# Nystrom attention with a ternary convolutional feed-forward: three meetings of the engines removed, the value weights loaded in halves, and the lower limit of the second ternary weight taken on ScalarE as a sign

## The diff under test

Three of the five meetings go: the one between the third and the first softmax (both sequences) and the one ahead of the feed-forward; waits on single semaphores stand in their place. The output-weight products (`g_bank`) move to PSUM banks 1, 3 and 2, which frees bank 0, and the two halves of the first softmax's first logit block are issued after the third and the sixth of the eight products. The load of Wv is split into two column halves with a semaphore each; the second half of a block's values is computed two blocks later than the first (`LAG2`). In the third softmax of sequence 1 VectorE keeps the first pass of each w2 piece, both pieces of a step in the first two of its four quarters, and ScalarE takes the second pass as `Sign` of the int16, in the quarters 1 and 2. The passes for w1 stay on VectorE.

```diff
@@ sp_program
-        self.barrier(sp, "sp")
+        sp.wait_ge(S["g_ps"], NPAIR)
         self.sp_ln(sp, 1, 0)
...
-        self.barrier(sp, "sp")
+        sp.wait_ge(S["zt_ps"], 2)
...
@@ sp_tern_load, sp_tern_store
-        elif N_DIR + 2 <= k < NPC + 2:
+        elif k < N_DIR + 2:
+            sp.wait_ge(S["wt_sg"], k - 1)
+        elif k < NPC + 2:
...
-        sp.wait_ge(S["wt_dv"], 2 * (k + 1))
+        sp.wait_ge(S["wt_sg"], k + 1)
@@ pe_program
-        for b in range(2, NB + LAG):
+        for b in range(2, NB + LAG2):
             if b < NB + 2:
                 self.pe_xl(pe, b - 2)
                 self.pe_ln_x(pe, 0, b - 2)
-            if b >= LAG:
+                self.pe_ln_q(pe, 0, b - 2)
+            if LAG <= b < NB + LAG:
                 self.pe_v(pe, 0, b - LAG, 0)
-            if b < NB + 2:
-                self.pe_ln_q(pe, 0, b - 2)
-            if b >= LAG:
-                self.pe_v(pe, 0, b - LAG, 1)
+            if b >= LAG2:
+                self.pe_v(pe, 0, b - LAG2, 1)
...
             self.pe_third(pe, s)
-            self.barrier(pe, "pe")
             self.pe_first(pe, s)
-            self.barrier(pe, "pe")
+            if s == 0:
+                self.barrier(pe, "pe")
@@ pe_third
             ins.then_inc(S["g_ps"], 1)
+            if pr in (2, 5):
+                self.pe_logits1(pe, s, 0, pr // 3)
...
-        return self.pp[(0, 1, 3)[pr % 3]]
+        return self.pp[(1, 3, 2)[pr % 3]]
@@ pe_s1_tp
+        if i == 0:
+            pe.wait_ge(S["g_ev0"], 4 * (s + 1))
+            pe.wait_ge(S["g_ev1"], 4 * (s + 1))
@@ pe_ffn
-        pe.wait_ge(S["wt_dv"], 4 * NPC)
+        pe.wait_ge(S["wt_dv"], 3 * NPC)
+        pe.wait_ge(S["wt_sg"], NPC)
+        pe.wait_ge(S["at_ev"], 2 * NSEQ * NB)
@@ new function
+    def act_tern(self, ac, k):
+        S = self.S
+        ti, t8 = self.tern_of(k)[1:]
+        ac.wait_ge(S["wt_dv"], k + 1)
+        ac.activation(t8, ti, AF.Sign, saturate=False).then_inc(S["wt_sg"], 1)
@@ dve_third
                 if s:
-                    self.dve_tern(ve, 2 * pr + n4 // 2, n4 % 2)
+                    if n4 < 2:
+                        self.dve_tern(ve, 2 * pr + n4, 0)
@@ act_program
-        for b in range(1, NB + LAG):
+        for b in range(1, NB + LAG2):
             self.act_z(ac, 0, b - 1)
             self.act_ex(ac, 0, b - 2)
+            self.act_eq(ac, 0, b - 2)
             self.act_q(ac, 0, b - 1)
             self.act_v(ac, 0, b - LAG, 0)
-            self.act_eq(ac, 0, b - 2)
-            self.act_v(ac, 0, b - LAG, 1)
+            self.act_v(ac, 0, b - LAG2, 1)
...
             self.act_third(ac, s)
-            self.barrier(ac, "act")
+            ac.wait_ge(S["inv_st"], 16 * (s + 1))
             self.act_first(ac, s)
-            self.barrier(ac, "act")
+            if s == 0:
+                self.barrier(ac, "act")
@@ act_third
+                if s and n4 in (1, 2):
+                    self.act_tern(ac, 2 * pr + n4 - 1)
@@ gp_program
-        self.gp_weight(gp, "Wv", self.slot[2], "w_v")
+        for half, sem in ((0, "w_v"), (1, "w_v1")):
+            cols = slice(half * 512, half * 512 + 512)
+            gp.dma_start(
+                out=self.slot[2].rearrange("p (k c) -> p k c", k=8)[:, :, cols],
+                in_=self.w_d["Wv"].rearrange("(k p) c -> p k c", p=128)[:, :, cols]
+            ).then_inc(S[sem], 16)
```

More of the change, by code:

```diff
@@ L34 @@
 LAG = 3
+LAG2 = 5
 BF = ml_dtypes.bfloat16
@@ L259, in semaphores @@
         names = """own_dve own_gp bar idb const ones blk
-        w_v w_q w_k w_qt w_o kt_tp kt_cp bdz inv_st inv_ld
+        w_v w_v1 w_q w_k w_qt w_o kt_tp kt_cp bdz inv_st inv_ld
         x_ld0 x_ld1 x_ld2 x_ld3 x_ld4 x_ld5 ln_mv ln_rstd ln_xn ln_z ln_rd ln_q ln_tx ln_tq ln_ex
@@ L269, in semaphores @@
         at_st1
-        wa_ld0 wa_ld1 wa_abs tot_ps wsc wt_ld0 wt_ld1 wt_dv wt_st0 wt_st1
+        wa_ld0 wa_ld1 wa_abs tot_ps wsc wt_ld0 wt_ld1 wt_dv wt_sg wt_st0 wt_st1
         w2_ld xq_ld iv_ld h_ps sm_ps h_ev h_seam h_edge h_a1 h_a3
@@ L344, in sp_program @@
             sp.wait_ge(S["wt_st%d" % i], 16 * (NPC - N_DIR) // 2)
-        sp.wait_ge(S["wt_dv"], 4 * NPC)
+        sp.wait_ge(S["wt_dv"], 3 * NPC)
         for i in range(2):
@@ L407, in sp_tern_load @@
             sp.wait_ge(S["wa_abs"], 2 * NPC - 1 + k)
-        elif N_DIR + 2 <= k < NPC + 2:
+        elif k < N_DIR + 2:
+            sp.wait_ge(S["wt_sg"], k - 1)
+        elif k < NPC + 2:
             sp.wait_ge(S["wt_st%d" % (k % 2)], 16 * ((k - N_DIR) // 2))
         else:
-            sp.wait_ge(S["wt_dv"], 2 * (k - 1))
+            sp.wait_ge(S["wt_dv"], 2 * (k - 1) - NPC)
         sp.dma_start(out=self.stg[k % 2], in_=self.weight_piece((k + NPC) % 32)
@@ L476, in pe_program @@
                 self.pe_ln_x(pe, 0, b - 2)
-            if b >= LAG:
+                self.pe_ln_q(pe, 0, b - 2)
+            if LAG <= b < NB + LAG:
                 self.pe_v(pe, 0, b - LAG, 0)
-            if b < NB + 2:
-                self.pe_ln_q(pe, 0, b - 2)
-            if b >= LAG:
-                self.pe_v(pe, 0, b - LAG, 1)
-            if b >= NB + LAG - NPAIR:
+            if b >= LAG2:
+                self.pe_v(pe, 0, b - LAG2, 1)
+            if NB + LAG - NPAIR <= b < NB + LAG:
                 self.pe_wkt(pe, 0, b - (NB + LAG - NPAIR), 4)
@@ L527, in pe_ln_q, with v_no @@
         ins.then_inc(S["ln_tq"], 1)
+    def v_no(self, s, b, half):
+        if s:
+            return 2 * (NB + b) + half
+        if half:
+            return b + min(b + LAG2 - LAG + 1, NB)
+        return b + max(b - LAG2 + LAG, 0)
     def pe_v(self, pe, s, b, half):
@@ L531, in pe_v @@
         g = s * NB + b
-        n = 2 * g + half
+        n = self.v_no(s, b, half)
         if half == 0:
@@ L535, in pe_v @@
             pe.wait_ge(S["ln_ex"], g + 1)
+        else:
+            pe.wait_ge(S["w_v1"], 16)
         if s:
@@ L769, in pe_third @@
         for pr in range(NPAIR):
-            if pr == 2:
+            if pr == 1:
                 pe.wait_ge(S["a1_ev1"], NPAIR * (s + 1))
+            elif pr == 2:
+                pe.wait_ge(S["a1_ev0"], NPAIR * (s + 1))
             elif pr >= 3:
@@ L824, in pe_first @@
         if s:
-            for i in range(NB + 1):
+            for i in range(1, NB + 1):
                 if i < NB:
@@ L838, in pe_first @@
                 self.pe_ln_x(pe, 1, i - 2)
-            if i < NB:
+            if 1 <= i < NB:
                 self.pe_logits1(pe, s, i, 0)
@@ L1001, in dve_program @@
             self.dve_third(ve, s)
-            self.barrier(ve, "dve")
             self.dve_first(ve, s)
-            self.barrier(ve, "dve")
+            if s == 0:
+                self.barrier(ve, "dve")
         self.dve_ffn(ve)
@@ L1217, in dve_hop, with tern_of @@
                     ins.then_inc(S["p_nx"], 1)
-    def dve_tern(self, ve, k, part):
-        S = self.S
-        w = 1 - k // NPC
+    def tern_of(self, k):
         st = self.stg[k % 2]
@@ L1232, in dve_tern @@
                 "p (h c) -> p h c", h=2)
+        return st2, ti, t8
+    def dve_tern(self, ve, k, part):
+        S = self.S
+        w = 1 - k // NPC
+        st2, ti, t8 = self.tern_of(k)
         if part == 0:
@@ L1237, in dve_tern @@
         else:
-            ve.wait_ge(S["wt_dv"], 2 * k + 1)
+            ve.wait_ge(S["wt_dv"], 2 * k + 1 - NPC)
             ve.tensor_scalar(t8, ti, -1.0, None, ALU.max,
                              saturate=False).then_inc(S["wt_dv"], 1)
+    def act_tern(self, ac, k):
+        S = self.S
+        ti, t8 = self.tern_of(k)[1:]
+        ac.wait_ge(S["wt_dv"], k + 1)
+        ac.activation(t8, ti, AF.Sign, saturate=False).then_inc(S["wt_sg"], 1)
     def dve_third_cp(self, ve, s, pr, q):
@@ L1552, in act_v @@
         if 0 <= b < NB:
-            n = 2 * (s * NB + b) + half
+            n = self.v_no(s, b, half)
             ac.wait_ge(S["v_ps"], n + 1)
@@ L1700, in act_ffn @@
         S = self.S
-        for i in range(2):
-            ac.wait_ge(S["at_st%d" % i], 16 * NB)
         for gt in range(NG):
@@ L1707, in act_ffn @@
                     self.act_out(ac, gt - 1, 0, (2, 3))
+                if gt == 0 and p == 0:
+                    for i in range(2):
+                        ac.wait_ge(S["at_st%d" % i], 16 * NB)
                 if p + 1 < NHP:
@@ L1810, in gp_program @@
             self.gp_weight(gp, "Wo", self.slot[0], "w_o")
-            self.barrier(gp, "gp")
             if s == 0:
@@ L1818, in gp_program @@
                         self.gp_weight(gp, "Wk", self.slot[1], "w_k")
-            self.barrier(gp, "gp")
+                self.barrier(gp, "gp")
         for i in range(2):
```

## The program it belongs to

```python
xn = layernorm(x)                                # over 1024, eps 1e-5
q, k, v = heads(xn@Wq)/8, heads(xn@Wk), heads(xn@Wv)   # 16 heads of 64
q_l, k_l = means of q, k over groups of 32 tokens      # 64 landmarks
s1 = softmax(q @ k_l.T)                          # "first softmax"
s2 = softmax(q_l @ k_l.T)
s3 = softmax(q_l @ k.T)                          # "third softmax"
attn = (s1 @ (pinv(s2, 6 iterations) @ (s3 @ v))) @ Wo + bo
h = bit_linear(xn, w1)             # 1024 -> 4096: activations rounded to int8 range,
h = silu(depthwise_conv3(h))       #   weights to -1/0/+1 by round(w/mean|w|) limited to [-1, 1]
out = x + attn + bit_linear(h, w2) # 4096 -> 1024
```

## The kernel as it stood

| | before |
|---|---|
| median of 3 runs | 1786.68 us |
| profiled execution, its own time | 1784.05 us |
| its span on the slowest core (core 3) | 1782.4 us |
| TensorE busy | 1582.5 us (89%) |
| VectorE busy | 1384.3 us (78%) |
| ScalarE busy | 1093.3 us (61%) |
| DMA, mean rate | 110 GB/s |
| chain that ended last | TensorE 57%, VectorE 19%, issue 11%, DMA 6%, ScalarE 5% |

### One profiled run, no edit

How to read it: one execution, slowest core, us unless ns; L and a number is a source line. 1 busy time by engine, 2 the same in 40 slices (tenths; PEclk the granted TensorE clock), 3 DMA queues, 4 the chain that set the end, 5 groups by cost and what they waited for, 6 DMA issues and landing times.

```text
span 1782.4 us, 30388 instructions; the slowest of 8 cores (1770.1 to 1782.4 us)
## 1 busy us (share of the span) xinstructions
PE 1582.5 (89%) x9900; PEld 789.2 (44%) x9900; DVE 1384.3 (78%) x2038; ACT 1093.3 (61%) x1628; POOL 119.3 (7%) x163
## 2 busy tenths in 40 slices
PE   4887786899977878998739999999999999999998
PEld 2454553444444553444314444444444444444443
DVE  6765557788857887886988889889899898998960
ACT  4764465778741233445767687777777777767751
POOL 2110000000000000000000110101101111011011
PEclk9999989999999999999969999999999999999999
DMA  9925753985236644666800380652907618166063
GB/s 202 198 80 144 204 174 125 217 223 175 90 118 145 141 168 148 201 201 125 102 17 1 63 109 2 105 68 42 113 18 101 72 29 117 27 91 81 11 84 48
DMA packets 61754, 195.25 MB, mean 110 GB/s; under 512 B 6656, under 2 KB 9120, under 8 KB 56224
## 3 DMA queue, kind: packets, MB, share of 16 engines
q0 software_dynamic: 27024, 69.21, 29.9%
q1 hardware_dynamic: 34576, 124.10, 22.6%
HBM read 168.11 MB, written 77.61 MB: 138 GB/s over the span
## 4 chain that ended last, share of the span: by engine, by line
PE 57%; DVE 19%; issue 11%; DMA 6%; ACT 5%; DVEq 1%; ACTq 0%; SPq 0%; POOL 0%; POOLq 0%
PE pp L934 18%; PE pp L893 17%; PE pp L733 4%; PE pp L791 4%; PE pp L817 3%; PE pp L544 3%; DVE rs L1393 2%; DVE rs L1431 2%; DMA xq_sp<-rs 2%; DVE rs L1387 2%; DMA wr<-Wv 1%; DVE rs L1409 1%; DMA wr<-w1T 1%; DMA rs<-x 1%; DVE rs L1357 1%
## 5 line engine op out<-in xcount | busy, mean ns | idle before, releaser
L893 PE MATMUL pp<-rs,wr 128*128 128x512 bf16 x2048 | 484.7, 381 | 22.5 <-DVE rs L1475 11.3
L934 PE MATMUL pp<-wr,ag 128*128 128x512 fp8e4 x2048 | 477.8, 379 | 0.0
L893 PEld LDWEIGHTS pp<-rs,wr 128*128 128x128 fp8e4 x2048 | 198.8, 98 | 261.6 <-issue 29.9
L934 PEld LDWEIGHTS pp<-wr,ag 128*128 128x128 bf16 x2048 | 200.6, 98 | 242.9 <-issue 5.1
L1785 ACT ACTIVATE rs<-rs,cb_sb,cw_sb 128x512 f32<-128x512 f32 x256 | 194.6, 807 | 92.5 <-DVE rs L1409 92.4
L1409 DVE TENSOR_TENSOR rs<-pp,rs 128x1024 f32<-128x1024 f32 x128 | 156.6, 1223 | 81.7 <-PE pp L893 77.6
L1747 ACT ACTIVATE hx<-rs 128x512 f32<-128x512 f32 x256 | 159.2, 628 | 52.7 <-DVE rs L1393 49.4
L1393 DVE SCALAR_TENSOR_TENSOR rs<-rs,cw_sb 128x512 f32<-128x512 f32 x256 | 180.1, 745 | 0.0
L1387 DVE SCALAR_TENSOR_TENSOR rs<-rs,cw_sb 128x512 f32<-128x512 f32 x256 | 179.8, 743 | 0.0
L1718 ACT CAST ag<-rs 128x1024 bf16<-128x1024 int16 x128 | 132.9, 1047 | 71.2 <-DVE rs L1475 62.1
L1475 DVE TENSOR_TENSOR rs<-hx,pp 128x1024 int16<-128x1024 f32 x128 | 145.5, 1215 | 10.6 <-PE pp L928 10.6
(11 more groups left out here) (163 smaller groups left out, 1723.3 us busy)
## 6 DMA issues: line engine op xcount, KB each, us to landing
wr<-w1T SPq DMA_DIRECT2D x32, 1024.0 KB, 6.2
wr<-w2T SPq DMA_DIRECT2D x32, 1024.0 KB, 6.8
rs<-x SPq DMA_DIRECT2D x32, 512.0 KB, 10.5
out<-rs SPq DMA_DIRECT2D x32, 512.0 KB, 2.7
out<-x POOLq DMA_DIRECT2D x8, 2048.0 KB, 26.7
out<-bo POOLq DMA_DIRECT2D x8, 2048.0 KB, 27.4
out<-rs POOLq DMA_DIRECT2D x64, 256.0 KB, 7.8
xq_sp<-rs SPq DMA_DIRECT2D x32, 256.0 KB, 4.5
```

The costliest lines, as they stand in the source:

```text
L893: ins = pe.matmul(pb[4 + 2 * (g % 2) + j], self.w1f[:, kc * DH + hc * 128: kc * DH + hc * 128 + 128], xq[:, kc], start=(kc == 0), stop=(kc ...
L934: return pe.matmul(self.pb[bank], self.h2q[:, hc * TT + tb * 128:hc * TT + tb * 128 + 128], self.w2f[:, hc * D + half * 512: hc * D + half ...
```

## On the chip

Change in run time: -0.29%.

The changed kernel takes 1782.63 us (median of 10 runs) against 1785.07 us of the kernel before beside it: a ratio of 0.9971, 95% interval 0.9957 to 0.9984, about 5 us less. (The medians include runs disturbed by a lower clock on one die; the ratio leaves them out, for both kernels.) The profiled execution took 1778.02 us; its slowest core is core 4.

The account below looks back on a forecast made before the run. The prediction had the feed-forward, over half of the time, keep its pace and the pseudo-inverse chain stay; gains of 5 + 2 + 4 + 3 = 14 us took 1786.7 to 1773 us, range 1760 to 1784.

Parts of the forecast that it names:

- the ternary pass: Third softmax of sequence 1: 16 passes (19.5 us) leave VectorE, ScalarE takes them at about 1.9 us each; counted as 4 us.
- the join ahead of the feed-forward: Ahead of the feed-forward: TensorE's idle of 2.90 us shrinks to the last eviction; counted as 2 us.
- the first stage: First stage: TensorE's 7.6 us wait for Wv goes, but DMA is loaded and VectorE sets the later pace; counted as 3 us.
- the joins between the third and the first softmax: Logits issued among output-weight products are nearly done when evictions end; first maximum about 2.5 us earlier, twice, 5 us.
- The rival case: Third softmax of sequence 1: Sign delays ScalarE's copies for the pseudo-inverse by 31 us, plus table loads; about 1795 us; slower had 0.06.

## Looking back

### Why the prediction was wrong

The forecast was 1773 us, 14 us less; measured was about 5 us less (0.9971). The median, 1782.63 us, lies near the upper end of the stated range of 1760 to 1784, but this is owed to the width of the range: of the four terms of the sum two held (4 us for the ternary pass, 2 for the join ahead of the feed-forward) and two failed. The main cause of the shortfall is the first stage, which lost about 3 us where 3 had been counted as gain: the new first stage alone, put into the kernel before, makes it slower, 1.0017 (1.0005 to 1.0029). The rest is the joins between the third and the first softmax, counted with 5 us, which gave about 1.

What was gained is mainly the second ternary pass of w2 on ScalarE. Put back on VectorE alone (with the first passes in their old places), it takes the whole gain away: 1.0011 (0.9992 to 1.0030) of the kernel before, against 0.9979 for the changed kernel on the same chip. In the stage itself, the third softmax of sequence 1, it is worth 4 us: from its landmarks to the first maximum of the first softmax 170.8 us with the pass, 166.6 with the sign. So of the 19.5 us taken off VectorE about a fifth reached the end of the stage. The forecast of 4 us came out, but its basis was thin: it held the 159 us of sequence 1 against the 156 of sequence 0, which has no such passes, and this gives 3; from the landmarks to the first maximum the kernel before takes 171.0 us in sequence 1 and 163.2 in sequence 0, which would have given 8. That the size was right is in part luck. ScalarE took the passes at 1.91 us each, the size estimated from its absolute-value pass. The rival case, with all 31 us of these passes on the chain of the pseudo-inverse and the time at about 1795 us, did not come: the pseudo-inverse ended 1.7 us sooner behind the logits too, and no table load was added. (31 less 19.5 and 10 makes 1788 us; the other 7 were table loads that it did not work out.)

Why the rest did not come, first: the first stage. The step that failed is "I count 3 us, with one more value half behind the end": the wait for Wv was counted as a gain, and the end was mentioned but not priced, and there were three more halves and not one. The load in halves does bring the first value matmul from 28.2 to 22.0 us. But the DMA engines are busy without a break there (mean busy share 1.00 to 1.06 up to 80 us on every core), and the lead shrinks: block 6 enters (its first statistics on VectorE) 6 us earlier, block 7 2 us, block 15 only 1 us, and the last block's copy comes 1.7 us earlier (3 where the old stage and one with the load in halves ran on one chip). The lag of five blocks and the new order of transposes and values then leave six value halves behind the last transposes where there were three, 11.5 us from the last copy to the last value eviction instead of 6.1. With Wv in one load and the lag and order kept, the landmarks begin 5.2 us later than with the old lag and order, on the same chip. That is the term: about 5 us lost by the lag and the order, 2 to 3 gained by the load, where +3 stood in the sum. Keeping the lag at the head and catching up in the middle of the stage brought the landmarks to 122.7 us, 1.5 before the old stage on that chip; whether the whole kernel gains by it is open, since its time (0.9976, 0.9955 to 0.9997) cannot be told from that of the change.

Second: the joins between the third and the first softmax, 5 us in the sum. The step that failed is that the logits, issued among the output-weight products, cost nothing because the products are held by their evictions. The products left TensorE too little idle time for 3.5 us of logits: from the first to the end of the last they took 5.1 us alone, and with the logits among them it is 7.0 without a gap, so about 1.6 us of idle time were there (an estimate: 5.1 less half of 7.0). The last eviction on VectorE comes 2.1 us later (7.91 us from the first product instead of 5.78), and from the first product to the first maximum it takes 7.83 us instead of 8.38 in sequence 0 and 8.49 in sequence 1. So the two joins gave 0.55 and 0.65 us. From the first maximum to the first transposes 0.8 us more then pass in sequence 0 and 0.5 less in sequence 1. The maximum also stands behind the evictions in VectorE's own order, so it could not have come earlier than the last of them. (The forecast took the last eviction to end at 285.65 us; that is VectorE's, and ScalarE's ended at 286.08, 0.2 us before the logits began.)

Third: the join ahead of the feed-forward was right, 2 us forecast and 2.0 measured: TensorE's idle time there is 0.93 us instead of 2.92 (means of 8 cores). The stage from the first maximum to the first feed-forward matmul went from 135.8 to 133.1 us; in the kernel that has only the new first stage and all five meetings it stays at 135.3.

Summed: 4.1 from the sign, 1.2 from the joins of the softmaxes, 0.5 behind the second of them and 2.0 from the last one, less 3.1 in the first stage and 0.8 behind the first join, make 3.9 us, with 5 measured. Left open is the logit loop of the third softmax of sequence 0, whose program did not change: it took 134.6 us before and 135.3 to 137.4 us in the seven other profiles, and no run isolates why.

### What to carry to other kernels

A wait at the head of a pipeline is worth only what of the lead arrives at its last block: compare the entry of the first and the last block in the trace before counting it, and price what a longer lag leaves behind the last block, by the durations of the rows (here the end lost about three microseconds more than the lead had gained). Work put into the shadow of another engine's evictions is free only up to the idle time that the rows show there; beyond it, here, it delayed those evictions. When an off-path engine takes over work of a loaded one, do not count the busy time saved (19.5 us here, of which 4 came). A stage of the same shape that lacks the work gives a better size, but a coarse one: here it gave 3 us or 8, by where the stages were cut.

### What the runs showed of the hardware

Two loads of half of Wv, issued 1 us apart on one queue, did not land at half and at the full time of the one load. In the changed kernel the first half landed 18.7 us after its issue, and the second 37.5 us after its own, while the whole load had taken 26.2 us; Wk followed 5 us earlier there (issued at 23.4 instead of 28.5 us) and x loads ran beside them. The split also made the packets smaller: up to 125 us the queue of the weight loads took 4160 packets instead of 3120 for the same 6.29 MB. Which of these delays the second half is not shown.

The sign of 2048 int16 elements into fp8 took 1893 to 1915 ns on ScalarE, and no table load stands between it and the exponentials around it: both kernels have two table loads of 1.28 us in all. The Trainium skill ("ScalarE: Activation LUTs", What ACT_TABLE_LOAD costs) gives 186 ns + 0.833 ns per element for an activation with immediate scale and bias, at one rate for every function, in fp32 and bf16; by this estimate it would be 1892 ns here. The trace, with int16 in and fp8 out, agrees with 1893 at the least and 1912 in the median.

The granted clock of TensorE first fell to 1.2 GHz at 32 to 38 us on all eight cores of the changed kernel, where value matmuls run from 22 us, and at 53 us or later in the kernel before, where they run from 28. With Wv in one load and the lag and order of the change, where they run from 29, it first fell between 38 and 146 us, by core. With the second halves caught up in the middle of the stage it was again lower between 40 and 80 us (0.90 to 0.96), and the landmarks still began 1.5 us before those of the old stage on that chip.
